# A two-hop graph attention kernel on one core: 8 of a hop's 14 lots of node rows processed in the hop's last step, two stores of the second product table on VectorE, 32 early gathers

## The chip, the cores and the metric

One core of a Trainium2 chip runs the whole kernel in one launch. The metric is the device time of an execution in microseconds (us), taken as the median of several runs. One further execution was recorded by the hardware profiler; "the trace" is that record, and its times count from its first instruction.

## The reference

There are N = 12500 nodes with rows of D = 64 floats, E = 212500 directed edges `(src, dst)` of 64 types, and a 128x64 matrix W. Two hops follow each other, and a layer norm ends the work:

```
a_input = concat(emb[head], emb[tail]);  e = leaky_relu(sum((a_input @ W) * rel[type]), 0.2)
alpha   = softmax of e over the edges of one head
emb     = normalize(segment_sum(alpha * emb[tail], head) + emb);  res = 0.5 * res + emb     (twice)
out     = layernorm(x + res)
```

## The kernel before

The nodes stand in 98 blocks of 128 rows, and 7 blocks make a lot, so there are `NS = 14` lots of `NG = 7` blocks. The kernel first sorts the edges by head on VectorE (VectorE's compare and swap lines 361 to 384; meanwhile TensorE and ScalarE make the first product tables `PT`, `PTlo`, that is lines 279 to 296 and 519 to 530). It adds one link per node, so that each node has one, and cuts the sorted list into `CHUNKS` = 1760 chunks of 128 links; 32 chunks (`CG`) make a group, 55 groups (`NGRP`) a hop.

A hop has two blocks of code, with all engines meeting between two blocks.

**The first block (names `s2`)** runs 56 steps. Step g computes the logits of group g and the weighted sums of group g - 1. For each chunk GpSimd gathers 128 tail rows of the table in DRAM into `G[:, p, u, 128:192]` (line 721; p is the parity of the group, so two groups fit). VectorE writes one-hot rows into `G[:, p, u, 0:128]` (line 840) and reduces products of TensorE to logits (line 850). Then the softmax of the group runs through short instructions (lines 831 to 874), ScalarE scales the gathered rows (line 814, `sc_ok`), TensorE multiplies them with the one-hot rows (line 785, `y_ok`), and VectorE adds each chunk's 65x128 result into the accumulator `acc` at a column read from a register (line 891, `acc_ok`); each add waits for the one before it. GpSimd may gather chunk u of group g only when ScalarE has scaled that chunk of group g - 2 (line 719). The step 55, the last, has no logits: only the sums of group 54. Every engine executes its own instructions in the order written.

**The second block (names `s3`)** turns `acc` into new node rows, lot by lot. TensorE transposes seven blocks of `acc` into PSUM (`rows`, line 983). VectorE's `gather` divides the sums by the weights' sum (lines 1108 to 1110) and adds the old rows, which SyncE loads (line 1113, `e_in`); ScalarE squares (line 1031 in hop 0; line 1042, seven instructions, in the final hop); VectorE's `sum_up` reduces and clamps (lines 1118, 1119; no reduction in the final hop); ScalarE takes the root (line 1035); VectorE's `unit` divides (lines 1123, 1124), which counts `e_new`. VectorE's order is gather(g), unit(g - 1), sum_up(g).

In hop 0 the second block also makes the product table of hop 1, for which TensorE and ScalarE have an order written out by hand in `table_work`. Per lot t it holds, on TensorE: `turn` (transposes, line 993), `product` (f32, line 1003), `first_off` (line 1009) and `second_off` (line 1015); on ScalarE: `turned_out` (`eTn`, line 1061), `high` (line 1065), `middle` (`midn` and the upper half of `PT`, lines 1071, 1072) and `low` (`PTlo`, line 1076). In the flow the order is product(t), turn(t+1), second(t-1), first(t); product(t) waits for `low` of lot t - 2. Up to two of these items follow each lot's `rows`. SyncE writes the new rows to the table of hop 1 in DRAM, VectorE clears `acc` (line 1166) and writes a mix for the residual (line 1170). As soon as all rows are in DRAM, GpSimd makes `EARLY[1]` = 48 gathers of hop 1 (line 118).

In the final hop the second block adds the residual and the layer norm: `center` (lines 1129 to 1131; it waits for the rows of the lot and for `res`, which SyncE loads behind the 14 lots), ScalarE's squares with accumulation (line 1050), `spread` (line 1135), root (line 1055), `normal` (lines 1139, 1141), and the store of `out` (line 958).

The old and new node rows stand in `G[:, :, :, 0:128]`, the place of the one-hot rows; `rows_of` says where.

Of the kernel before, what the change touches and what calls it, by code (L numbers as in the profile page):

```python
# [6 lines left out]
def gnn_kernel(nc, x, src, dst, etype, rel, W, out):  # L7
# [3 lines left out]
    L = 128  # L11
    N, D = x.shape
    E = src.shape[0]
# [35 lines left out]
    with ctx:  # L49
# [53 lines left out]
        EARLY = [24, 48]  # L103


        spots = G[:, :, :, :].rearrange("l p u w -> l (p u) w")

        def rows_of(b0, b1):
            assert b0 // (NB // 2) == (b1 - 1) // (NB // 2)
            side = b0 // (NB // 2)  # L110
            return spots[:, b0 - side * NB // 2:b1 - side * NB // 2, side * D:(side + 1) * D]
# [10 lines left out]
        with ExitStack() as s0:  # L122
# [88 lines left out]
            def _(sp):  # L211
# [7 lines left out]
                halves = ((0, NB // 2), (NB // 2, NB))  # L219
                for b0, b1 in ((0, NB // 2), (NB // 2, NB - 1)):  # L220
                    sp.dma_start(rows_of(b0, b1), x[b0 * L:b1 * L, :].rearrange("(b p) d -> p b d", p=L)).then_inc(xloads, 16)
                sp.dma_start(rows_of(NB - 1, NB)[0:N - (NB - 1) * L, 0, :], x[(NB - 1) * L:N, :]).then_inc(xloads, 16)
                sp.wait_ge(xloads, 48)
                for b0, b1 in halves:
                    sp.dma_start(tab[0].rearrange("(b p) d -> p b d", p=L)[:, b0:b1, :], rows_of(b0, b1)).then_inc(zrow, 16)
                sp.wait_ge(zrow, 32)
# [19 lines left out]
            def _(gp):  # L246
# [15 lines left out]
                gp.wait_ge(zrow, 32)  # L262
# [3 lines left out]
            def _(pe):  # L266
# [19 lines left out]
                pe.wait_ge(xloads, 48)  # L286
# [315 lines left out]
        NG = 7  # L602
        NS = NB // NG
# [13 lines left out]
        for hop in range(HOPS):  # L617
            final = hop == HOPS - 1
            hops = ExitStack()
            C0, G0 = hop * CHUNKS, hop * NGRP  # L620

            with ExitStack() as s2:
# [23 lines left out]
                psY = pb(s2, f"psY{hop}", [V, 8, L])  # L646
                block = s2.enter_context(nc.Block())
# [27 lines left out]
                def _(sp):  # L675
# [3 lines left out]
                    def step(g, p, k, logits, sums):  # L679
                        if not logits:  # L680
                            return
# [44 lines left out]
                def _(pe):  # L726
# [18 lines left out]
                    def step(g, p, k, logits, sums):  # L745
                        pq, q = 1 - p, g - 1
                        for u in range(CG):
# [28 lines left out]
                            if u == 9:  # L776
# [3 lines left out]
                                nc.tensor.transpose(psL[:, 256:256 + CG], arg[:, :], ident[0:CG, 0:CG]).then_inc(w_ok, 1)  # L780
                            for v in ((2 * (u - 12), 2 * (u - 12) + 1) if 12 <= u < 28 else ()):
# [7 lines left out]
                def _(act):  # L789
# [4 lines left out]
                    def step(g, p, k, logits, sums):  # L794
# [13 lines left out]
                        for v in range(CG):  # L808
# [5 lines left out]
                            nc.scalar.activation(wr[:, h, v % 16, 0:D], G[:, pq, v, L:L + D], ACT.Copy, scale=wS[:, pq, v:v + 1]).then_inc(sc_ok, 1)  # L814
                    steps(act, step)

                @block.vector
                def _(dve):
# [7 lines left out]
                    def step(g, p, k, logits, sums):  # L826
# [7 lines left out]
                        for u in range(CG):  # L834
# [66 lines left out]
            with ExitStack() as s3:  # L901
                res = sb(s3, f"res{hop}", [L, NB, D])
                agg = sb(s3, f"agg{hop}", [L, 2, NG, D])
                tmp = sb(s3, f"tmp{hop}", [L, 2, NG, D])
# [290 lines left out]
```

## Time and profile before

| | us |
|---|---|
| median of 3 runs | 5572.1 (5568.55 to 5572.51) |
| the profiled execution | 5581.3 |
| its span, first to last instruction | 5579.6 |
| busy: TensorE / VectorE / ScalarE / GpSimd | 3021.6 / 4062.0 / 1351.9 / 3363.5 |

The busy times are sums over the whole span, in which stages with different limits follow each other: the sort (to about 888 us), the first block of hop 0 (928 to 3147), the second block of hop 0 (3147 to 3276), and the same for hop 1 (3276 to 5475, 5475 to 5580). Times that are given below as "us after the block's start" count from the first SyncE instruction of that block.

### The profile page before, as it was taken

To read this page: it belongs to the slowest core of one execution; us is meant where nothing else is said; L and a number is where in the kernel's file an instruction comes from. 1 tells how busy PE (TensorE), PEld (TensorE's weight loads), DVE (VectorE), ACT (ScalarE), POOL (GpSimd) and SP (SyncE) were. 2 spreads that over 40 slices of the span, in tenths; PEclk is the share of its full clock that TensorE was granted. 3 is DMA by queue.
4 is the path that set the end of the run, shared out by engine and by line. 5 is a ranking of instruction groups with operands and counts; after the bars stand their busy time and mean duration, and the time that the engine had idled before them with its cause. 6 is when DMAs were issued, how large, how long until landed. Compare 5 with 4: busy or idle time off the path is not lost. (4 is left out here: it accounts for less than half of the span.)

```text
span 5579.6 us, 102626 instructions
## 1 busy us (share of the span) xinstructions
PE 3021.6 (54%) x23525; PEld 2376.2 (43%) x23525; DVE 4062.0 (73%) x14407; ACT 1351.9 (24%) x4964; POOL 3363.5 (60%) x3535
## 2 busy tenths in 40 slices
PE   4411102566665656566666676656666565656562
PEld 1211102445554545454544445444455444545451
DVE  8599996767676767777776657677767677776777
ACT  3333222121212222121212342212122221212125
POOL 0000004777777777777777267777777777777770
PEclk9955555777677767777777667777767777777775
DMA  2000002222222222222222432222222222222223
GB/s 65 0 0 0 0 0 68 55 54 55 54 55 54 55 54 54 55 51 54 54 55 54 80 79 55 54 54 54 55 54 54 54 53 55 51 58 51 55 50 70
DMA packets 260830, 276.45 MB, mean 50 GB/s; under 512 B 166797, under 2 KB 175213, under 8 KB 260454
## 3 DMA queue, kind: packets, MB, share of 16 engines
q0 software_dynamic: 112640, 115.57, 10.7%
q1 hardware_dynamic: 147814, 157.55, 9.4%
q14 instruction: 346, 2.83, 0.2%
q8 instruction: 30, 0.49, 0.0%
HBM read 256.78 MB, written 16.09 MB: 49 GB/s over the span
## 5 line engine op out<-in xcount | busy, mean ns | idle before, releaser
L721 POOL DMA_INDIRECT G<-rows,ixs x3448 | 3281.4, 952 | 1072.4 <-issue 1017.6
L891 DVE SCALAR_TENSOR_TENSOR acc<-acc,aS,psY 65x128 f32 x3520 | 1206.3, 343 | 818.4 <-PE psY L785 556.7
L736 PE MATMUL psX<-PT,oht 128*128 x3532 | 942.6, 267 | 1195.3 <-DVE logit L850 1050.1
L785 PE MATMUL psY<-G,wr 128*65 128x128 f32 x7040 | 1310.0, 318 | 174.2 <-DVE acc L891 149.7
L850 DVE CUSTOM_DVE_ANT_0 junk<-psX,G 128x192 f32<-128x192 f32 x3520 | 1157.7, 346 | 232.8 <-DMA G<-rows,ixs 190.2
L736 PEld LDWEIGHTS psX<-PT,oht 128*128 128x128 bf16 x3532 | 409.8, 116 | 1477.1 <-issue 1461.5
L785 PEld LDWEIGHTS psY<-G,wr 128*65 128x65 f32 x7040 | 914.8, 166 | 265.3 <-issue 227.0
L739 PE MATMUL psX<-v2lo,oht 128*128 128x128 bf16 x3532 | 951.6, 269 | 0.0
L738 PE MATMUL psX<-v,oht 128*128 128x128 bf16 x3532 | 949.9, 269 | 0.0
L737 PE MATMUL psX<-PTlo,oht 128*128 x3532 | 930.9, 264 | 0.1
L814 ACT ACTIVATE wr<-G,wS 128x64 f32<-128x64 f32 x3520 | 862.9, 334 | 0.0
L801 ACT ACTIVATE arow<-dec 1x32 f32<-1x32 f32 x110 | 25.1, 228 | 2892.3 <-DVE dec L870 2892.3
L118 POOL DMA_INDIRECT G<-rows,ixs x72 | 76.1, 1057 | 1003.6 <-DVE ixs L486 882.3
L840 DVE TENSOR_TENSOR G<-psI,offs 128x1024 f32<-128x1024 f32 x440 | 534.2, 1214 | 2.5
L739 PEld LDWEIGHTS psX<-v2lo,oht 128*128 128x128 bf16 x3532 | 441.6, 125 | 0.0
L737 PEld LDWEIGHTS psX<-PTlo,oht 128*128 128x128 bf16 x3532 | 413.1, 117 | 39.8
L738 PEld LDWEIGHTS psX<-v,oht 128*128 128x128 bf16 x3532 | 421.7, 119 | 0.0
L304 PE MATMUL psK<-identb,keys 128*128 128x128 bf16 x322 | 42.9, 306 | 566.8 <-DVEq L422 566.7
L304 PEld LDWEIGHTS psK<-identb,keys 128*128 128x128 bf16 x322 | 33.5, 158 | 578.5 <-DVEq L422 577.5
L823 DVE TENSOR_SCALAR oht<-tb,tcol 128x1024 bf16<-128x1024 bf16 x444 | 233.1, 525 | 56.4 <-DVE G L840 18.8
L850 DVE DVE_READ_ACCUMULATOR2_ANT logit<- 128x1 f32 x3520 | 273.6, 78 | 0.0
L377 DVE COPY_PREDICATED pay<-swap,pay 128x896 f32<-128x896 uint16 (+4 forms) x217 | 224.8, 1037 | 5.5 <-ACT held L556 0.4
(176 smaller groups left out, 2481.6 us busy)
## 6 DMA issues: line engine op xcount, KB each, us to landing
tb<-types_lin SPq DMA_DIRECT2D x222, 512.0 KB
G<-rows,ixs POOLq DMA_INDIRECT x3520, 2.4
G<-rows SPq DMA_DIRECT2D x28, 224.0 KB, 4.7
res<-rows SPq DMA_DIRECT2D x28, 224.0 KB, 4.8
mt<-marks_d SPq DMA_DIRECT2D x110, 48.1 KB
rows<-G SPq DMA_DIRECT2D x2, 1568.0 KB, 12.4
rows<-G SPq DMA_DIRECT2D x14, 224.0 KB, 3.2
rows<-res SPq DMA_DIRECT2D x14, 224.0 KB, 4.2
```

The lines of the kernel that those rows point to most:

```text
L377: last = nc.vector.copy_predicated(lo(pay), m, hi(pay))
L721: nc.gpsimd.indirect_dma_start(G[:, p, u, L:L + D], None, tab[hop], bass.IndirectOffsetOnAxis(ap=ixs[:, p, u:u + 1], axis=0)).then_inc(gat ...
L736: nc.tensor.matmul(x[:, 0:L], piece, PT[:, bass.ds(first, L)], start=True, stop=False)
L737: nc.tensor.matmul(x[:, 0:L], piece, PTlo[:, bass.ds(first, L)], start=False, stop=True)
L738: nc.tensor.matmul(x[:, L:2 * L], piece, v2[:, :], start=True, stop=False)
L739: nc.tensor.matmul(x[:, L:2 * L], piece, v2lo[:, :], start=False, stop=True).then_inc(x_ok, 1)
L785: nc.tensor.matmul(psY[:, v % 8, :], wr[:, v // 16, v % 16, :], G[:, pq, v, 0:L], start=True, stop=True).then_inc(y_ok, 1)
L814: nc.scalar.activation(wr[:, h, v % 16, 0:D], G[:, pq, v, L:L + D], ACT.Copy, scale=wS[:, pq, v:v + 1]).then_inc(sc_ok, 1)
L823: nc.vector.tensor_scalar(oht[:, piece, :, :].rearrange("t a e -> t (a e)"), tb[:, half, off:off + 8 * L], tcol[:, :], None, ALU.is_equal) ...
L840: link(nc.vector.tensor_tensor(G[:, p, u:u + 8, 0:L], psI[:, 0:L].unsqueeze(1).to_broadcast([L, 8, L]), offs[:, bass.ds(CG * g + u, 8)].un ...
L850: nc.vector.tensor_tensor_reduce(junk[:, u % 8, :], psX[:, u % 8, 0:L + D], G[:, p, u, :], 1.0, 0.0, ALU.mult, ALU.add, logit[:, p, u:u + ...
L891: nc.vector.scalar_tensor_tensor(spot, spot, aS[:, pq, v:v + 1], psY[:, v % 8, :], ALU.mult, ALU.add).then_inc(acc_ok, 1)
```

## The change

A lot's nodes are complete before the last group if their links all lie in the groups before it; the 8 first lots (`AL = 8`) are, by an assertion on the counts. The change has these parts.

1. The functions `rows`, `gather`, `square`, `root`, `square_sums`, `sum_up` and `unit` move out of the second block, and the last step of the first block calls them for lots 0 to 7, at the places `PE_AT`, `DVE_AT` and `ACT_AT`. Their PSUM place there is a part of `psX`. SyncE loads the 8 lots in that step. The second block processes lots 8 to 13.
2. `rows_of` puts blocks 0 to 55 into the half of `G` with parity 1 and the others into parity 0; the loads and stores of `x` at the start are in four pieces instead of two.
3. In the second block of hop 0 one item of `table_work` follows the `rows` of each lot from 8 on. For lots 2 to 13 VectorE stores the upper half of `PT` and `PTlo`, which ScalarE did; between those stores it clears `acc` in six pieces and makes the mix, two lots at a time, the last four lots behind the last store.
4. SyncE loads `res` in hop 0 behind the stores of the new rows, and in the final hop alternately with the lots.
5. `EARLY[1]` is 32 instead of 48.
6. `st` has 6 instead of 9 columns, `tmp` is no longer written by the layer norm's squares.

```diff
-        EARLY = [24, 48]
+        EARLY = [24, 32]
+        QUARTER = 4 * NG
         def rows_of(b0, b1):
-            side = b0 // (NB // 2)
-            return spots[:, b0 - side * NB // 2:b1 - side * NB // 2, side * D:(side + 1) * D]
+            q = b0 // QUARTER
+            side = q % 2
+            return G[:, 1 - q // 2, b0 - q * QUARTER:b1 - q * QUARTER, side * D:(side + 1) * D]
...
+        PE_AT = [9, 10, 11, 14, 17, 20, 23, 26]
+        DVE_AT = [9, 10, 12, 15, 18, 21, 24, 27]
+        ACT_AT = [3, 5, 7, 11, 15, 19, 23, 27]
...  SyncE, last step
+                            sp.wait_ge(y_ok, C0 + CG * (NGRP - 1))
+                            for n in range(AL):
+                                sp.dma_start(lot(n), tab[hop].rearrange("(b p) d -> p b d", p=L)[:, part(n), :]).then_inc(e_in[n], 16)
...  TensorE, last step, at place u, ahead of the chunk products of u
+                            if not logits and u in PE_AT:
+                                pe.wait_ge(acc_ok, C0 + CG * (NGRP - 1))
+                                rows(pe, PE_AT.index(u))
...  ScalarE, last step, behind the scaling of chunk v
+                            if not logits and v in ACT_AT:
+                                n = ACT_AT.index(v)
+                                (square_sums if final else square)(act, n)
+                                if n:
+                                    root(act, n - 1)
...  VectorE, last step, at place u, ahead of the adds of u (chunks 2(u-14), 2(u-14)+1)
+                            if not logits and u in DVE_AT:
+                                n = DVE_AT.index(u)
+                                gather(dve, link, n)
+                                if n >= 1:
+                                    sum_up(dve, link, n - 1)
+                                if n >= 2:
+                                    unit(dve, link, n - 2)
+                            if not logits and u == 30:
+                                sum_up(dve, link, AL - 1)
+                                unit(dve, link, AL - 2)
+                            if not logits and u == 31:
+                                unit(dve, link, AL - 1)
...  second block
-                    for g in range(NS):
-                        n = 0 if g < 3 else (1 if g % 3 == 0 else 2)
+                    for g in range(AL, NS):
+                        n = 1
                         yield g, order[at:at + n]
...  SyncE
                     for g in range(NS):
-                        sp.dma_start(lot(g), tv[:, part(g), :]).then_inc(e_in[g], 16)
-                    for g in range(NS):
-                        sp.dma_start(res[:, part(g), :], t0[:, part(g), :]).then_inc(r_in[g], 16)
+                        if g + AL < NS:
+                            sp.dma_start(lot(g + AL), tv[:, part(g + AL), :]).then_inc(e_in[g + AL], 16)
+                        if final:
+                            sp.dma_start(res[:, part(g), :], t0[:, part(g), :]).then_inc(r_in[g], 16)
...  ScalarE: middle and low
-                        nc.scalar.copy(midn[:, g % 2, :], psQ[0:T, g % 2, 0:NG * L])
-                        nc.scalar.copy(PT[T:2 * T, cols(g)], psQ[T:2 * T, g % 2, 0:NG * L]).then_inc(mid_new, 1)
+                        last = nc.scalar.copy(midn[:, g % 2, :], psQ[0:T, g % 2, 0:NG * L])
+                        if g < SHARED:
+                            last = nc.scalar.copy(PT[T:2 * T, cols(g)], psQ[T:2 * T, g % 2, 0:NG * L])
+                        last.then_inc(mid_new, 1)
...  VectorE, hop 0, behind its lots (SHARED = 2)
-                        link(nc.vector.memset(acc[:, :], 0.0))
...
+                        for g in range(SHARED, NS):
+                            dve.wait_ge(m2_new, g + 1)
+                            nc.vector.tensor_copy(PT[T:2 * T, cols(g)], psQ[T:2 * T, g % 2, 0:NG * L])
+                            dve.wait_ge(m3_new, g + 1)
+                            nc.vector.tensor_copy(PTlo[0:T, cols(g)], psQ[0:T, g % 2, 0:NG * L]).then_inc(p_new, 1)
+                            j = g - SHARED
+                            if j < 6:
+                                nc.vector.memset(acc[:, j * SIXTH:(j + 1) * SIXTH], 0.0)
+                            else:
...
+                                for m in range(2 * (j - 6), 2 * (j - 5) if j < 11 else NS):
+                                    dve.wait_ge(r_in[m], 16)
+                                    nc.vector.scalar_tensor_tensor(res[:, part(m), :], res[:, part(m), :], 2.5, lot(m), ALU.mult, ALU.add).then_inc(mix_ok, 1)
```

## Rows read from the trace of the kernel before

**Rows 1.** Costliest groups: line, tiles, count, busy us, mean ns, idle before, releasers
```profile
L721 POOL DMA_INDIRECT G<-rows,ixs x3448 | 3281.4, 952 | 1072.4 <-issue 1017.6
```

**Rows 2.** GpSimd in order of time: start us, us, line, tiles, [idle before, releaser]
```profile
3210.62 0.95 POOL L118 DMA_INDIRECT G<-rows,ixs  x1 [99.98 <-DMA rows<-G]
...
3271.15 0.95 POOL L118 DMA_INDIRECT G<-rows,ixs  x1 [0.30 <-issue]
3276.95 0.95 POOL L721 DMA_INDIRECT G<-rows,ixs  x1 [4.85 <-POOLq L901]
...
3310.50 0.95 POOL L721 DMA_INDIRECT G<-rows,ixs  x1 [13.52 <-ACT wr L814]
```

**Rows 3.** Windows: stretch, us, busy of PE, PEld, DVE, ACT, POOL, PEclk, DMA, GB/s
```profile
3127.00:3147.00 20.00, 12.52 (x64) 10.57 (x65) 11.01 (x32) 7.92 (x34) 0.00 (x0) 0.74 0.00 1
...
3241.00:3261.00 20.00, 19.34 (x45) 7.22 (x43) 0.00 (x0) 13.07 (x15) 15.13 (x16) 0.50 0.13 26
```

**Rows 4.** VectorE in order of time, last step of hop 0
```profile
3125.71 0.28 DVE L874 TENSOR_TENSOR arg<-lT,arg 32x128 f32<-32x128 f32 x1
3129.58 1.77 DVE L891 SCALAR_TENSOR_TENSOR acc<-acc,aS,psY 65x128 f32 x4 [3.59 <-PE psY L785]
...
3144.91 1.77 DVE L891 SCALAR_TENSOR_TENSOR acc<-acc,aS,psY 65x128 f32 x4 [0.20 <-DVE acc L891]
```

**Rows 5.** VectorE in order of time, second block of hop 0
```profile
3154.49 0.19 DVE L1123 RECIPROCAL st<-st 128x7 f32<-128x7 f32 x1
...
3155.26 0.61 DVE L1118 TENSOR_REDUCE st<-tmp 128x7 f32<-128x448 f32 x1
...
3157.73 0.19 DVE L1123 RECIPROCAL st<-st 128x7 f32<-128x7 f32 x1
```

**Rows 6.** TensorE in order of time: last step, then second block, hop 0
```profile
3126.35 0.29 PE L780 MATMUL psL<-ident,arg 32*128 32x32 f32 x1
...
3216.62 3.32 PE L1003 MATMUL psQn<-eTn,wqp 64*128 64x512 f32 x4 [0.22 <-ACT PTlo L1076]
3219.87 1.70 PE L993 MATMUL psEn<-ident,G 128*64 128x128 f32 x7
3221.50 0.95 PE L1015 MATMUL psQn<-midn,lessb 64*64 64x512 bf16 x2
...
3265.02 3.32 PE L1003 MATMUL psQn<-eTn,wqp 64*128 64x512 f32 x4 [0.22 <-ACT PTlo L1076]
```

**Rows 7.** ScalarE in order of time, end of that block and start of hop 1
```profile
3273.15 0.90 ACT L1076 CAST PTlo<-psQn 64x896 bf16<-64x896 f32 x1 [1.04 <-PE psQn L1015]
3276.32 0.27 ACT L790 COPY psI<-iota 128x128 f32<-128x128 f32 x1 [2.28 <-PEq L901]
```

**Rows 8.** Groups by line: count, busy us, mean ns, idle before
```profile
L850 DVE CUSTOM_DVE_ANT_0 junk<-psX,G 128x192 f32<-128x192 f32 x3520 | 1157.7, 346 | 232.8 <-DMA G<-rows,ixs 190.2 <-PE psX L739 18.5 <-DVE lT L857 16.9
...
L1110 DVE TENSOR_TENSOR agg<-psR,st 128x448 f32<-128x448 f32 x28 | 17.5, 624 | 1.0
...
L488 DVE CAST ix<-payO 128x1792 int32<-128x1792 f32 x1 | 1.1, 1093 | 0.0
```

**Rows 9.** DMA issues of the page: count, KB each, median us to landing
```profile
rows<-res SPq DMA_DIRECT2D x14, 224.0 KB, 4.2
```

**Rows 10.** SyncE in order of time, second block of the final hop
```profile
5475.62 14.24 SPq L948 DMA_DIRECT2D G<-rows  x14
```

**Rows 11.** VectorE in order of time, second block of the final hop
```profile
5479.65 0.62 DVE L1113 TENSOR_TENSOR G<-G,agg 128x448 f32<-128x448 f32 x1 [1.88 <-DMA G<-rows]
5482.12 0.17 DVE L1119 TENSOR_SCALAR st<-st 128x7 f32<-128x7 f32 x1 [1.85 <-ACT tmp L1042]
...
5494.52 0.63 DVE L1129 SCALAR_TENSOR_TENSOR res<-res,G 128x448 f32<-128x448 f32 x1 [9.72 <-DMA res<-rows]
...
5498.49 0.17 DVE L1135 TENSOR_SCALAR st<-st 128x7 f32<-128x7 f32 x1 [0.69 <-ACT tmp L1050]
...
5535.25 0.62 DVE L1129 SCALAR_TENSOR_TENSOR res<-res,G 128x448 f32<-128x448 f32 x1
```

More of the change, by code:

```diff
@@ L620, in gnn_kernel, with part, lot, rows @@
             C0, G0 = hop * CHUNKS, hop * NGRP
+            agg = sb(hops, f"agg{hop}", [L, 2, NG, D])
+            tmp = sb(hops, f"tmp{hop}", [L, 2, NG, D])
+            st = sb(hops, f"st{hop}", [L, 6, NB])
+            def part(g):
+                return slice(g * NG, (g + 1) * NG)
+            def lot(g):
+                return rows_of(g * NG, (g + 1) * NG)
+            sums_at = {}
+            def rows(pe, g):
+                if g >= 2:
+                    pe.wait_ge(nrow, hop * NS + g - 1)
+                for k in range(NG):
+                    b = g * NG + k
+                    last = nc.tensor.transpose(sums_at["in"](g)[:, k * V:(k + 1) * V], acc[:, b * L:(b + 1) * L], ident[0:V, 0:V])
+                last.then_inc(n_tr, 1)
@@ new lines, in square, with root, square_sums @@
+            def square(act, g):
+                act.wait_ge(nsq, hop * NS + g + 1)
+                nc.scalar.activation(tmp[:, g % 2, :, :], lot(g), ACT.Square).then_inc(nsum, 1)
+            def root(act, g):
+                act.wait_ge(nroot, hop * NS + g + 1)
+                nc.scalar.activation(st[:, 2, part(g)], st[:, 1, part(g)], ACT.Sqrt).then_inc(rooted, 1)
+            def square_sums(act, g):
+                act.wait_ge(nsq, hop * NS + g + 1)
+                for k in range(NG):
+                    b = g * NG + k
+                    last = nc.scalar.activation(tmp[:, g % 2, k, :], lot(g)[:, k, :], ACT.Square, accum_out=st[:, 3, b:b + 1])
+                last.then_inc(nsum, 1)
@@ new lines, in sum_up, with unit @@
+            def sum_up(dve, link, g):
+                dve.wait_ge(nsum, hop * NS + g + 1)
+                if not final:
+                    link(nc.vector.tensor_reduce(st[:, 3, part(g)], tmp[:, g % 2, :, :], AX.X, ALU.add))
+                nc.vector.tensor_scalar(st[:, 1, part(g)], st[:, 3, part(g)], 1.0e-24, None, ALU.max).then_inc(nroot, 1)
+            def unit(dve, link, g):
+                dve.wait_ge(rooted, hop * NS + g + 1)
+                link(nc.vector.reciprocal(st[:, 0, part(g)], st[:, 2, part(g)]))
+                nc.vector.tensor_tensor(lot(g), lot(g), over(0, g), ALU.mult).then_inc(e_new, 1)
@@ L959, in _ @@
                     if not final:
+                        for g in range(NS):
+                            sp.dma_start(res[:, part(g), :], t0[:, part(g), :]).then_inc(r_in[g], 16)
                         for g in range(NS):
@@ L977, in _ @@
                 def _(pe):
-                    def rows(g):
-                        if g >= 2:
-                            pe.wait_ge(nrow, hop * NS + g - 1)
-                        for k in range(NG):
-                            b = g * NG + k
-                            last = nc.tensor.transpose(psR[:, g % 2, k * V:(k + 1) * V], acc[:, b * L:(b + 1) * L], ident[0:V, 0:V])
-                        last.then_inc(n_tr, 1)
                     halves = (slice(0, 4 * L), slice(4 * L, NG * L))
@@ L1017, in _ @@
                     if final:
-                        for g in range(NS):
-                            rows(g)
+                        for g in range(AL, NS):
+                            rows(pe, g)
                     else:
@@ L1022, in _ @@
                             if g < NS:
-                                rows(g)
+                                rows(pe, g)
                             for kind, t in work:
@@ L1090, in _ @@
                             if g < NS:
-                                square(g)
-                                root(g)
+                                square(act, g)
+                                root(act, g)
                             for kind, t in work:
```

134 lines of the change are left out of this document (58 added, 76 removed).

## The prediction

> **What bounds the kernel now.** I read the costliest groups first. GpSimd issues 3448 gathers of 0.952 us with "issue" gaps of 1017.6 us in all, 0.30 each, so 1.25 us per gather and 40 us per group of 32 [rows 1]. In the loops of both hops that is the bound; a faster or slower loop on the other engines isn't touched by the change. What the change touches lies between the loops, so I then read GpSimd in order of time: it has nothing to do from the last gather of hop 0 to 3210.62, and hop 1's own gathers begin at 3276.95, when the second block is over [rows 2]. Whatever the last step and the second block take is therefore paid in full, once per hop, and the reader needs for each which engine ends it.
>
> *Last step.* The short softmax instructions end at 3125.99, then VectorE waits 3.59 us for the first products, and from 3129.58 to 3146.68 it adds 32 chunks, eight fours of 1.77 with 0.20 and more between them, 2.9 us of gaps in 17.1 [rows 4]. In the window 3127 to 3147 it shows 11.01 us of 20 busy [rows 3], but most of the gaps belong to adds that wait for one another, in order. VectorE ends this step.
>
> *Second block of hop 0.* 3146.68 to 3276.32, 129.6 us [rows 4, 7]. VectorE's lots are a part of it only: the table chain on TensorE and ScalarE ends it. Products start 6.91 us apart, (3265.02 - 3216.62) / 7 [rows 6], TensorE is busy 19.34 of 20 us at a granted clock of 0.50, the lower level of 1.2 GHz, and VectorE 0.00 in that window [rows 3].
>
> *Second block of the final hop.* VectorE waits 1.88 us for the first lot, 1.85 for squares and then 9.72 for `res`, whose loads stand behind 14 lots at 1.02 each (14.24 / 14) [rows 10, 11].
>
> **The change part by part.** A lot costs VectorE 3.24 us in hop 0 (3154.49 to 3157.73: unit, reduction, clamp, gather) and, without the reduction of 0.61 and its gap, 2.6 us in the final hop [rows 5].
>
> *Last step, hop 0.* Eight lots are 8 x 3.24 = 25.9 us on the engine that ends the step. What they fill is the wait of 3.59 us, and not all of it: the first gather needs `rows(0)`, which TensorE starts behind line 780 (3126.35 + 0.29 [rows 6]); with some 1.2 us for the seven small transposes (the seven of 128 rows took 1.70 [rows 6]), the gather starts 1.9 us after 3125.99. So 1.7 us are filled. At the end the adds of chunks 28 to 31 wait for ScalarE's scaling behind square(7) and root(6), and unit(7) for a root: 0.7 us, an estimate from the short waits in [rows 11]. 25.9 - 1.7 + 0.7 = **+24.9**. The bounds: all of the window's idle 9.0 us filled [rows 3] gives +16.9; nothing filled, +27. I take the near end, since the adds keep their order and their waits.
>
> *Second block, hop 0.* VectorE has six lots: the first lands 4.0 us after the start (5479.65 - 5475.62, the same load [rows 10, 11]), and 6 x 3.24 follow. `turn` of lot 0 can run at once, but ScalarE's `eTn` stands behind the root of lot 8, so product 0 starts at about 7.2; the transposes of lot 10 stand behind that product (3.32) on TensorE, which costs VectorE 2.3. The last rows are ready at 4.0 + 19.4 + 2.3 = 25.7. Product 2 waits for `eTn` and `PTlo` of lot 0 behind the last root, 0.9 each [rows 7]: 26.7. Product 3 follows an old period later: 33.6 (before, lot 3 came later because several lots' transposes and copies stood between).
>
> From there VectorE stores `PTlo`. The chain of a period is product (3216.62 to 3219.87, 3.25), turn (to 3221.50, 1.63), second (0.95) [rows 6], then the store, then the next product but one. No row shows a VectorE copy out of PSUM with 896 elements. With a PSUM source 192 elements took 0.346 us and 448 took 0.624 [rows 8]; on that line 896 are 1.1 us. Below, a copy within SBUF of 1792 elements took 1.093 [rows 8], so 0.55; above, twice 0.624, 1.25. I take 1.1, the rows with the same source. With 0.25 us for two hand-overs the period is 5.83 + 1.1 + 0.25 = 7.2 against 6.91: ScalarE's store took 0.90 [rows 7] in the same place, so the move of that store takes the chain to a slower engine, and the upper half of `PT`, which moves too, was never late. With the low end TensorE's own four pieces, 3.25 + 1.63 + 0.9 + 0.9 = 6.7, are the period. The Trainium skill (VectorE: DVE Perf Modes, "Why PSUM operands drop a tier") says that an fp32 operand in PSUM holds VectorE to one element per cycle; by it the low end falls away and the period is 7.2; no row here shows the copy itself.
>
> Product 13 then starts at 33.6 + 10 x 7.2 = 105.6. Before, from there to the end of the last `PTlo` were 9.03 us (3265.02 to 3274.05 [rows 6, 7]); without the `PT` store between and with the slower one, 8.3. Behind it now stand four mixes of 448 elements (0.62 each, the size of [rows 8]), 2.5, the landing of the last mix, 4.2 [rows 9], and the meeting of the engines, 2.27 as before [rows 7]. 105.6 + 8.3 + 2.5 + 4.2 + 2.3 = 122.9, so **-6.7** (-12 at a period of 6.7, -5 with 1.25 for the copy). Clearing `acc` in pieces and the other mixes lie in VectorE's free 5 us of each period. The early gathers start some 30 us into the block and 32 take 40: hidden, as 48 would be.
>
> *32 early gathers.* Before, hop 1 began with 16 gathers, and the 17th waited 13.52 us, to 3310.50, for ScalarE's scaling of group 0: 33.55 us after the start [rows 2]. Now 32 stand there, 32 x 1.25 = 40.0 us. The scaling comes at the same distance from the start, so **+6.5** (bounds: 0, and 16 x 1.25 = 20 if that wait stayed); the loop behind it is GpSimd's and gives nothing back.
>
> *Last step, final hop.* 8 x 2.6 = 20.8, less 1.7. On top: the first root needs a table load of ScalarE and VectorE's unit(0) meets it (about 1.3), the seven squares with accumulation take longer than the gather that follows (1.85 of waiting in [rows 11]; 0.7 here), and chunks 24 to 31 wait for scaling behind squares (2.5, from the same 1.85 and a four's 1.77). **+23.6**, between +12 and +26.
>
> *Second block, final hop.* `res` of lot 0 is now the second load: 4.03 + 1.02 = 5.05 after the start. Center to center then goes by ScalarE's squares, since no gather lies between: 5494.52 to 5498.49 and 0.1, 4.07 us [rows 11]. Center of lot 7 starts at 5.05 + 7 x 4.07 + 1.74 (the gather of lot 8 ahead of it) = 35.3; before, 5535.25 - 5475.62 = 59.6 [rows 10, 11]. From there both have the same six lots. **-24.3**, -20 if the interleaved loads come late.
>
> The start of the kernel (loads in four pieces) lies beside VectorE's sort; the code moved adds no instructions to the loops. Its cost there is taken as nothing, and up to 1 us if cover fails.
>
> Sum: 24.9 - 6.7 + 6.5 + 23.6 - 24.3 = **+24.0**. On the profiled 5581.3 that is 5605; the median stands 9.2 us lower, so I forecast 5572.1 + 24 less about 1 for register loads of the adds that the lots hide: 5595. The reason in one sentence: VectorE's lots move from places where another engine or a load set the end to a step where VectorE does.
>
> **The rivals.**
>
> *1. The lots fill the step's gaps.* If VectorE's 9.0 us of idle in 3127 to 3147 take lots in both hops, the terms are +16.9 and +12: 16.9 - 6.7 + 6.5 + 12 - 24.3 = +4, 5576, no change that can be told. For it: the busy share of 55% [rows 3]. Against it: behind 3129.58 the gaps are 0.4 us on average (2.9 in seven), each between two adds of a chain [rows 4], and lots stand at eight places only.
>
> *2. Faster: TensorE's clock rises in the table chain.* With rows out of the way TensorE's stream gets denser from product 2 on. At 2.4 GHz its pieces would halve: 1.63 + 0.82 + 0.47 + 1.1 + 0.25 = 4.3 per lot, 24 + 11 x 4.3 = 71 at product 13, 5.8 + 2.5 + 4.2 + 2.3 behind it: 86 instead of 129.6. The sum is then -13, 5559; it decides once the period falls below about 5.2. Against it: at 19.34 of 20 us busy the granted clock was 0.50 [rows 3], and the mix of instructions per lot stays. The Trainium skill (TensorE: Matmul & The Clock Gate, "What's actually happening") says that sustained work on TensorE lifts the clock to 2.4 GHz; by that rule this stretch would have been at the full level already, and the trace does not agree.
>
> *3. Slower still:* the missing 16 gathers cost their full 20 us: 5609.
>
> **How the numbers follow.** About 0.2% (11 us) is what a measurement of this kernel can tell from no change. Forecast 0.66 (5584 to 5606 by its own bounds), rival 1 0.14, rival 2 0.12, rival 3 0.04, and 0.04 for a gain I don't see. Slower is the forecast and rival 3: 0.70. Rival 1 is no change, with a little of rival 2: 0.15. Faster the rest: 0.15. The range reaches over most of rival 1 and to rival 3: 5566 to 5609.
>
> **What would show it.** Right: the step after the last logits of hop 0 lasts about 45 us from the last softmax instruction instead of 20.7; products from lot 4 on stand 7.1 to 7.2 apart at a clock of 0.50; a VectorE store from PSUM takes 1.1 us; four mixes and a write stand behind the last; hop 1's 33rd gather starts 40 us after its first without a wait; the final block's wait for `res` is about 5 us and its span 77 instead of 101. Wrong: products less than 6.7 apart, or VectorE's last step under 36 us.

## The result, and the profile after

The changed kernel takes 5583.65 us (median of 12 runs; without a disturbed run at 11279.62, which the comparison leaves out, 5580.78, from 5562.65 to 5593.69), the kernel before 5570.6 (12 runs, 5568.55 to 5572.51). The ratio is 1.0020, with a 95% interval of 1.0012 to 1.0028: 11 us slower. The forecast was +24, 5595. What also has to be explained is the spread, 31 us against 4. The profiled execution took 5577.31 us with a span of 5575.2. The profiled execution of before was some 10 us over its median: each gather of its loop took 3 ns more (952 ns against 949 after, [rows 1], times 3448 is 10 us). So spans can't be subtracted; stages can.

TensorE in order of time, end of the table chain of hop 0 (start us, us, line, tiles, [idle before, releaser]):
```profile
3226.94 3.32 PE L1095 MATMUL psQn<-eTn,wqp 64*128 64x512 f32 x4 [0.41 <-DVE PTlo L1228]
3234.04 3.32 PE L1095 MATMUL psQn<-eTn,wqp 64*128 64x512 f32 x4 [0.41 <-DVE PTlo L1228]
3237.29 1.70 PE L1085 MATMUL psEn<-ident,G 128*64 128x128 f32 x7
...
3241.14 1.74 PE L1095 MATMUL psQn<-eTn,wqp 64*128 64x512 f32 x4 [0.41 <-DVE PTlo L1228]
3242.81 0.95 PE L1085 MATMUL psEn<-ident,G 128*64 128x128 f32 x7
...
3258.70 1.74 PE L1095 MATMUL psQn<-eTn,wqp 64*128 64x512 f32 x4 [0.78 <-DVE PTlo L1228]
```
Products 4 to 8 stand 7.10 us apart. Product 9, at 3241.14, takes half the time of those of [rows 6], and from there they come 4.39 apart ((3258.70 - 3241.14) / 4). The windows show why; the clock is the last column but two:
```profile
3205.00:3225.00 20.00, 18.78 (x43) 7.42 (x43) 11.39 (x9) 7.39 (x9) 15.12 (x17) 0.50 0.37 64
3225.00:3245.00 20.00, 18.19 (x48) 6.78 (x47) 12.66 (x10) 9.04 (x11) 6.58 (x7) 0.60 0.07 14
3245.00:3265.00 20.00, 14.75 (x54) 5.93 (x55) 16.20 (x21) 10.53 (x12) 0.00 (x0) 0.91 0.54 108
```
0.50 is the lower level of 1.2 GHz; from 3241 to 3261 the stream runs at the upper, 2.4 GHz. Such a change in the midst of the chain is called a rise below. VectorE in the same stretch, the stores and what stands behind the last of them:
```profile
3211.51 1.08 DVE L1228 CAST PTlo<-psQn 64x896 bf16<-64x896 f32 x1 [2.70 <-PE psQn L1107]
...
3264.34 1.08 DVE L1228 CAST PTlo<-psQn 64x896 bf16<-64x896 f32 x1
3265.35 2.21 DVE L1237 SCALAR_TENSOR_TENSOR res<-res,G 128x448 f32<-128x448 f32 x4
```
The block ends where SyncE begins hop 1, 4.5 us after the last mix (3265.35 + 2.21):
```profile
3272.05 0.36 SPq L750 DMA_DIRECT2D tb<-types_lin  x1
```
GpSimd, from the first early gather into hop 1:
```profile
3193.75 0.94 POOL L122 DMA_INDIRECT G<-rows,ixs  x1 [87.63 <-DMA rows<-G]
...
3232.46 0.94 POOL L122 DMA_INDIRECT G<-rows,ixs  x1 [0.30 <-issue]
3272.68 0.94 POOL L801 DMA_INDIRECT G<-rows,ixs  x1 [39.28 <-POOLq L1003]
...
3312.90 0.94 POOL L801 DMA_INDIRECT G<-rows,ixs  x1 [0.30 <-issue]
```
VectorE in the last step of hop 0 (from the last softmax instruction), and at the end of the final hop's:
```profile
3120.56 0.28 DVE L964 TENSOR_TENSOR arg<-lT,arg 32x128 f32<-32x128 f32 x1
3122.48 0.17 DVE L677 TENSOR_SCALAR st<-psX 128x7 f32<-128x7 f32 x1 [1.64 <-PE psX L650]
...
3161.39 1.77 DVE L993 SCALAR_TENSOR_TENSOR acc<-acc,aS,psY 65x128 f32 x4 [1.15 <-PE psY L868]
...
3164.80 0.62 DVE L693 TENSOR_TENSOR G<-G,st 128x448 f32<-128x448 f32 x1
```
```profile
5493.48 1.77 DVE L993 SCALAR_TENSOR_TENSOR acc<-acc,aS,psY 65x128 f32 x4 [2.73 <-PE psY L868]
...
5496.24 0.62 DVE L693 TENSOR_TENSOR G<-G,st 128x448 f32<-128x448 f32 x1
5501.24 0.62 DVE L1184 SCALAR_TENSOR_TENSOR res<-res,G 128x448 f32<-128x448 f32 x1 [4.37 <-DMA res<-rows]
```
SyncE's queue in the final block, and center of lot 7 on VectorE:
```profile
5497.15 0.36 SPq L1046 DMA_DIRECT2D G<-rows  x1
...
5572.70 0.53 SPq L1067 DMA_DIRECT2D out_dram<-res  x1
```
```profile
5530.59 0.62 DVE L1184 SCALAR_TENSOR_TENSOR res<-res,G 128x448 f32<-128x448 f32 x1
```

| Stage | Before, us | After, us | Change | Forecast |
|---|---|---|---|---|
| Last step, hop 0 | 20.7 | 44.6 | +23.9 | +24.9 |
| Second block, hop 0 | 129.4 | 106.3 | -23.1 | -6.7 |
| Hop 1: first gather to the first of group 2 (the 17th before, the 33rd after) | 33.55 | 40.2 | +6.7 | +6.5 |
| Last step, final hop | 20.4 | 44.3 | +23.9 | +23.6 |
| Second block, final hop (first load to last store) | 101.5 | 75.6 | -26.0 | -24.3 |

The sum is +5.4: 5576 on before's median, and the execution took 5577.31. Four terms came out; the second block of hop 0 didn't.

### The profile page after: what moved, and what is told of

It reads as the page before. It is cut to its first block and busy times, and to the rows that moved or that the text cites. A ratio compares the mean times of both kernels' runs of the same rounds, so it can differ in the third digit from the quotient of the medians.

```text
span 5575.2 us, 102648 instructions
## 1 busy us (share of the span) xinstructions
PE 3001.2 (54%) x23518; PEld 2365.0 (42%) x23525; DVE 4091.1 (73%) x14436; ACT 1331.8 (24%) x4940; POOL 3352.7 (60%) x3535
```

## The experiments

Theory 1: VectorE's stores let TensorE's clock rise in the table chain. Theory 2: the lots moved out do. What was forecast, no rise, is what both have to beat. Every ratio is to the kernel before, run on the same chip.

**One part at a time.** *e1_scalar_stores*, the change without VectorE's stores:
```diff
-                SHARED = 2
+                SHARED = NS          # ScalarE stores every lot; VectorE clears acc whole, then mixes
```


> The changed kernel with one part undone: ScalarE again stores all of the table (both parts that VectorE had taken), VectorE clears acc in one piece and mixes at its end. Theory 1 (the VectorE stores let TensorE's clock rise in the table chain): the granted clock stays at 0.50 through the chain, products stand 6.9 apart to the last, the second block of hop 0 lasts about 114 us (129.6 before, 106.3 after), and the times lie close together at about 5583, within some 5 us, as those of the kernel before do. Theory 2 (the rise comes from the denser stream of TensorE that the lots moved out leave behind, whoever stores): the clock rises here too, products fall to about 4.2 apart for the rest of the chain, and the times scatter over 20 us or more with a median of 5575 or less.

5582.58 us (10 runs), ratio 1.0021 (1.0012 to 1.0031). Eight runs lie between 5580.11 and 5584.84, where theory 1 put all; two at 5558.80 and 5566.79. The first of those is the profiled one; its TensorE:
```profile
3191.75 3.32 PE L1095 MATMUL psQn<-eTn,wqp 64*128 64x512 f32 x4 [3.06 <-ACT PTlo L1155]
...
3198.66 1.74 PE L1095 MATMUL psQn<-eTn,wqp 64*128 64x512 f32 x4 [0.23 <-ACT PTlo L1155]
...
3243.72 1.74 PE L1095 MATMUL psQn<-eTn,wqp 64*128 64x512 f32 x4 [0.90 <-ACT PTlo L1155]
```
The clock rose at product 3 and stayed up. The stores are not needed for a rise, but without them it is rare.

*e2_stores_only*, the stores alone on the kernel before (its diff is that part of the change's).

> The kernel before with one part of the change alone: VectorE stores the upper half of PT and PTlo for lots 2 to 13; all lots stay in the second block, 48 early gathers. Theory 1 (the stores let the clock rise): in a part of the runs products fall from 7.1 to 4.4 apart towards the end of the chain; times scatter over 20 us, the median 5555 to 5575. Theory 2 (the lots moved out let it rise): clock 0.50 throughout, products 7.1 apart, four mixes and a write behind the last store: 2.1 us for eleven longer periods and some 6 behind them, 5578 to 5580, close together.

5581.03 (11 runs, 5568.45 to 5584.05), 1.0018 (1.0009 to 1.0027). Three runs lie at 5568 to 5576. In the profile products 2 to 13 are all at the low clock:
```profile
3204.65 3.32 PE L1005 MATMUL psQn<-eTn,wqp 64*128 64x512 f32 x4 [8.61 <-DVE PTlo L1177]
...
3268.56 3.32 PE L1005 MATMUL psQn<-eTn,wqp 64*128 64x512 f32 x4 [0.41 <-DVE PTlo L1177]
...
3284.43 0.94 POOL L721 DMA_INDIRECT G<-rows,ixs  x1 [18.02 <-POOLq L901]
```
So the stores cost some 13 us where the clock stays low, more than theory 2's sum (+8): here they stand behind all 14 lots on VectorE, and product 4 waits 8.61 us for the first of them. Hop 1's first gather waited 18.02 us after the last early one, 13 more than before, so rises can show in these times, up to 13 us. From product 4 on the products are 7.10 apart, as in the changed kernel, yet a rise is seldom. Neither theory holds as it was put.

*e3_48_early* (`EARLY = [24, 48]` in the changed kernel).

> The changed kernel with 48 early gathers in hop 1 as before, all else as changed. By the term +6.7 (hop 1's 33rd gather 40.2 us after its first against 33.55 before): 6.7 us below the changed kernel, median about 5577, hop 1's group 2 begins some 33.5 us after its first gather with a wait of about 13 us for ScalarE's scaling; scatter as wide as the changed kernel's. Rival (the wait for the scaling comes later, since the loop's other engines need the 40 us): no change, 5584. Another: 48 gathers reach past the end of the shorter block (60 us from about 3194, the block ends near 3272), where a rise of the clock would make it end earlier still: then 0 to 3 us of the gain are lost.

5568.29 (11 runs, 5561.89 to 5580.59), 1.0000 (0.9991 to 1.0009). Its profile:
```profile
3251.45 0.94 POOL L122 DMA_INDIRECT G<-rows,ixs  x1 [0.30 <-issue]
3282.11 0.94 POOL L801 DMA_INDIRECT G<-rows,ixs  x1 [29.72 <-POOLq L1003]
...
3315.99 0.94 POOL L801 DMA_INDIRECT G<-rows,ixs  x1 [14.07 <-ACT wr L897]
```
Hop 1's 17th gather, again the first of group 2, comes 33.9 us after the first, so 32 early gathers cost 6.3 and the term is right. The median fell by more; the moment of the rise scatters (in this execution it came at product 13 only), but that this is all of the rest isn't shown.

*e4_alternate*, on the kernel before, final hop alone:
```diff
                         sp.dma_start(lot(g), tv[:, part(g), :]).then_inc(e_in[g], 16)
-                    for g in range(NS):
-                        sp.dma_start(res[:, part(g), :], ...).then_inc(r_in[g], 16)
+                        if final:
+                            sp.dma_start(res[:, part(g), :], ...).then_inc(r_in[g], 16)
```
(In hop 0 the loads of `res` stay behind the lots; that part is left out here.)

> The kernel before with one part of the change alone: in the final hop's second block, the loads of res alternate with those of the lots. All lots stay in that block. By the wait of 9.72 us for res behind 14 lots, which is the only thing that this takes away: 9 to 10 us below the kernel before, about 5561, times close together, the wait for res gone. Rival (the interleaved loads come late for the lots, each lot now 2.04 us behind the last instead of 1.02): 0 to -5 us, with waits for a lot's load in their place.

5560.23 (11 runs, 5558.01 to 5563.23), 0.9983 (0.9974 to 0.9992): 9.3 us faster, the fastest of all the versions by its median. Center of lot 0 no longer waits (9.72 in [rows 11]):
```profile
5467.17 0.63 DVE L1116 TENSOR_TENSOR G<-G,agg 128x448 f32<-128x448 f32 x1 [2.11 <-DMA G<-rows]
5472.36 0.63 DVE L1132 SCALAR_TENSOR_TENSOR res<-res,G 128x448 f32<-128x448 f32 x1
```
*e5_final_only*, lots in the last step of the final hop alone (`AL = 8 if final else 0`, hop 0 as before).

> The changed kernel with lots in the last step of the final hop alone; in hop 0 the last step, the second block and the stores are as in the kernel before, with 48 early gathers. By the terms of the final hop as the trace of the changed kernel has them, +23.9 and -26: 2 us below the kernel before, about 5567.5, times close together, since hop 0's chain is that of before. Rival (the final hop gains nothing by the lots, only by res loaded earlier, and they cost their 24 in full): 5580 or more. If the times scatter over 15 us or more, the rise of the clock does not hang on anything changed in hop 0.

5571.42 (11 runs, 5568.54 to 5575.64) against 5572.56, 0.9999 (0.9990 to 1.0008). +23.9 and -26.0 nearly cancel. By e4, 9.3 us can be had by the loads of `res` alone, with no lot moved.

*after_again*, the changed kernel unaltered.

> The changed kernel once more, for a second profile and more times beside the others of this chip. If the clock of TensorE rises at another moment of the table chain from one execution to the next, the profile has the rise at another product than number 9, or none, and the time differs from 5577 by 2.7 us for each product that comes 7.10 instead of 4.39 us after the last; without a rise some 5593. If the rise belongs to the program, it stands at product 9 again and the time near 5577.

5579.92 (11 runs, 5569.27 to 5593.94), 1.0014 (1.0005 to 1.0023). The profile, of an execution of 5585.22:
```profile
3254.74 3.32 PE L1095 MATMUL psQn<-eTn,wqp 64*128 64x512 f32 x4 [0.40 <-DVE PTlo L1228]
3261.84 1.74 PE L1095 MATMUL psQn<-eTn,wqp 64*128 64x512 f32 x4 [0.40 <-DVE PTlo L1228]
3266.23 1.74 PE L1095 MATMUL psQn<-eTn,wqp 64*128 64x512 f32 x4 [0.78 <-DVE PTlo L1228]
```
Now the rise is at product 12, three later, and the time 7.91 longer; 3 x 2.71 is 8.1. That gives the size, and it fits the spread: one interval at the lower level costs 2.71 us, and the moment differs from execution to execution. The end of the block, from product 13 on, took 13.3 us in both profiles and 15.2 in e2's at the low clock (3268.56 to 3283.80). So without a rise: 5585.22 + 2.71 + 1.9 = 5590, and the four slowest of 22 runs are at 5590.64 to 5593.94, up to 4 us above it; the times of before beside them scatter over 5.4.

**What lets it rise.** *e7_gap_short* and *e8_gap_long* lengthen TensorE's idle in the kernel before, without VectorE:
```diff
-                        nc.scalar.copy(PTlo[0:T, cols(g)], psQ[...]).then_inc(p_new, 1)
+                        nc.scalar.copy(PTlo[0:T, cols(g)], psQ[...])
+                        nc.scalar.copy(junkn[:, 0:64], psQ[0:T, g % 2, 0:64]).then_inc(p_new, 1)   # e8: 768
```


> The kernel before with one small copy more on ScalarE (64 x 64, thrown away) between the store of PTlo and its release of the next product: TensorE's idle gap before each product grows from 0.22 to about 0.45 us, as with VectorE's stores (0.41), but VectorE stores nothing. If the gaps in TensorE's stream let its clock rise: in some of the runs the products fall to about 4.7 apart from some point on, the times scatter over 10 us or more, the fastest below 5565. If it is something else of VectorE's stores: clock 0.50 throughout, 8 to 12 periods longer by 0.22, about 5572, within 5 us.

> The same with a copy of 64 x 768: the gap before each product grows to about 1.0 us, the period to 7.7. If gaps let the clock rise, and longer ones sooner: nearly all runs show it, early in the chain, products then some 5.3 apart, median below 5570 in spite of 0.8 us more per period. If gaps don't matter: clock 0.50, 8 to 12 periods longer by 0.8, 5576 to 5580, within 5 us.

5573.27 (5568.15 to 5575.62), 1.0001 (0.9991 to 1.0010), and 5578.14 (5574.92 to 5581.48), 1.0010 (1.0001 to 1.0019). By the times neither gained, but both profiles have rises that come and go. In e7's:
```profile
3223.47 1.74 PE L1004 MATMUL psQn<-eTn,wqp 64*128 64x512 f32 x4 [0.33 <-ACT junkn L1078]
3228.08 1.74 PE L1004 MATMUL psQn<-eTn,wqp 64*128 64x512 f32 x4 [1.01 <-ACT junkn L1078]
3233.42 3.32 PE L1004 MATMUL psQn<-eTn,wqp 64*128 64x512 f32 x4 [0.33 <-ACT junkn L1078]
```
I took idle for the cause, and then filled it. *e10_filled* and *e15_after_product* do so in the changed kernel, with a transpose or with more of the product:
```diff
+                        if g >= 4:
+                            pe.wait_ge(nrow, NS)
+                            nc.tensor.transpose(psR[:, 0, 0:L], ident[:, :], ident[:, :])
+                            # e15: nc.tensor.matmul(psR[:, 0, 0:L], both, flat[:, 0:L], ...)
                         if g >= 2:
                             pe.wait_ge(p_new, g - 1)
```


> The changed kernel with its gap filled: from product 4 on TensorE transposes the identity once more (some 0.24 us, thrown away) while it waits for VectorE's store, so that the idle before each product falls from 0.41 to about 0.17 us; the period stays 7.10. Theory (idle gaps before the products let the clock rise at changing moments): no rise, products 7.1 apart at a clock of 0.50 to the last, the second block of hop 0 about 122 us, and the times close together near 5594, the changed kernel's slowest, which is the forecast on record. Rival (the rise comes from the longer period or the VectorE stores, and the gap is only beside it): times scatter from 5565 to 5594 as the changed kernel's.

> The changed kernel with its idle gap filled by 128 columns more of the product (some 0.47 us, thrown away) from product 4 on; everything else, VectorE's stores, lots and early gathers among it, as changed. If the clock stays low where TensorE's time is filled with the product and rises where it idles or transposes: clock 0.50 to the last product, some 7.15 us apart, nearly all times within 4 us of each other at 5593 to 5597, the forecast on record (a run in which it rises ahead of product 4 may come out faster). If the rise comes with VectorE's stores, with a period over 7 us or with the lots moved, whatever fills the gap: times scatter from 5562 to 5594 as before.

5575.0 (12 runs, 5562.30 to 5590.91), 1.0010 (0.9999 to 1.0021), and 5575.5 (12 runs, 5561.20 to 5592.07), 1.0009 (1.0000 to 1.0017). Both scatter as the changed kernel does. In e10's profile there is no idle before product 6, and the clock rises all the same; in e15's at product 13:
```profile
3214.30 3.35 PE L1098 MATMUL psQn<-eTn,wqp 64*128 64x512 f32 x4
3221.34 1.77 PE L1098 MATMUL psQn<-eTn,wqp 64*128 64x512 f32 x4
```
So idle before the product isn't needed for a rise, nor does it matter which of these two fills it. *e12_transpose_more*, *e13_product_more* and *e16_transposes_more* put the same lines (one transpose, one product, two transposes, from product 7) into the kernel before.

> The kernel before with one transpose of the identity more (0.24 us, thrown away) ahead of each product from number 7 on, and nothing else: TensorE's idle goes from 0.22 to nothing, the products stand 7.03 apart instead of 6.91, VectorE stores nothing. If it is the time between products that lets the clock rise (6.91 never did, 7.02 to 7.6 did): a rise in some of the runs, the fastest 5 us or more below 5571. If idle time or VectorE's stores are needed: clock 0.50, 7 periods longer by 0.12, about 5572, within 3 us of each other.

> The same with 128 columns more of the product itself (64 rows, some 0.47 us) in place of the transpose: products about 7.27 apart, no idle, and the share of product in TensorE's work goes up instead of down. If the time between products decides: a rise in some of the runs, times scatter over 5 us or more. If it is the lighter mix of work (more transposes, or idle) that lets it rise: clock 0.50, 5573 to 5574, close together.

> The kernel before with two transposes of the identity more ahead of each product from number 7 on: no idle, products some 7.1 apart, as far as with 128 columns more of the product, which left the clock at 0.50. If transposes in place of the product let it rise: in some of the runs products fall to about 4.9 apart, times scatter over 5 us or more, the fastest below 5565. If idle time or the lots moved out are needed: 5571 to 5573, within 4 us.

5570.32, 1.0001 (0.9992 to 1.0010); 5569.51, 1.0000 (0.9991 to 1.0009); 5571.02, 0.9999 (0.9991 to 1.0008). In e12's and e13's profiles the clock stays at 0.50, at 6.87 and 7.09 us per product. e16's profile taught most:
```profile
3218.60 3.35 PE L1007 MATMUL psQn<-eTn,wqp 64*128 64x512 f32 x4
3225.68 1.77 PE L1007 MATMUL psQn<-eTn,wqp 64*128 64x512 f32 x4
...
3247.89 1.77 PE L1007 MATMUL psQn<-eTn,wqp 64*128 64x512 f32 x4 [0.36 <-ACT PTlo L1080]
```
```profile
3265.98 0.94 POOL L118 DMA_INDIRECT G<-rows,ixs  x1 [0.30 <-issue]
3271.78 0.94 POOL L721 DMA_INDIRECT G<-rows,ixs  x1 [4.85 <-POOLq L901]
```
The clock rose at product 8, the chain ended some 13 us sooner (product 13 at 3247.89 instead of 3218.60 + 6 x 7.05; two expectations below say 16 and 17, more than these rows give), and the execution took 5570.94: nothing gained. Hop 1's first gather follows the last early one by 5.80 us, as (within 0.01) in the kernel before (3271.15 and 3276.95, [rows 2]) and in e4, e7, e8, e9, e11 and e14. **With 48 early gathers GpSimd ends the block of the kernel before, not the table chain.** Where the 5.80 stands, times can't show a rise; the expectations above, which took them as evidence, were wrong on that.

*e17_before_32*, `EARLY = [24, 32]` in the kernel before, uncovers its chain.

> The kernel before with 32 early gathers in hop 1 instead of 48, and nothing else. With 48, hop 1's first gather follows the last early one by 5.8 us in every profile of the kernel before and of those made from it, even in one where the table chain ended 16 us sooner: the early gathers end the block there, and a faster chain can't show in the time. With 32 they end 20 us sooner and the table chain ends the block. If the clock rises in the chain of the kernel before too, in some executions, and the gathers only hid it: times scatter over 10 us or more, from about 5562 to 5578. If it never rises without the rest of the change: 5576 to 5578 (6.5 us for the 16 gathers missing at hop 1's start), within 4 us of each other, as all of before.

5574.74 (11 runs), 1.0003 (0.9994 to 1.0012): nine runs at 5572.44 to 5578.75, two at 5557.35 and 5562.46. The profile of one of the nine: no rise, and hop 1's first gather waits for the block's other engines instead of following its own.
```profile
3268.98 0.94 POOL L721 DMA_INDIRECT G<-rows,ixs  x1 [22.91 <-POOLq L901]
```
ScalarE, its last store and the start of hop 1:
```profile
3267.18 0.90 ACT L1076 CAST PTlo<-psQn 64x896 bf16<-64x896 f32 x1 [1.04 <-PE psQn L1015]
3268.36 0.27 ACT L790 COPY psI<-iota 128x128 f32<-128x128 f32 x1 [0.28 <-PEq L901]
```
So the rise isn't the change's own. By the times it comes in the chain of before too, in 2 of 11 runs (in e1 in 2 of 10), and the early gathers hid it there.

**Towards a better version.** On top of e4: *e9_gap_early* (e8's copy behind lots 0 to 5 alone), *e11_gap_mid* (half of it, lots 0 to 8), *e18_best_try* (e17's 32 gathers, e16's transposes) and *e14_halves* (`PTlo` of lots 5 to 13 stored by ScalarE and VectorE at once, mixes between).

> The kernel before with res loaded between the lots in the final hop (which gave -9.3), and the long idle gap (ScalarE's copy of 64 x 768, thrown away) behind the stores of lots 0 to 5 alone. If a gap lifts the clock and the short gaps of the rest (0.90 us at 4.51 us per product) then keep it up: products 4.5 apart from about product 7, gain 7 x 2.4 less 4 to 5 for the copies: 5548 to 5552 where it rises, 5566 where it doesn't. If the clock falls back as soon as the long gaps end: 5563 to 5566, close together.

> The same with a copy of 64 x 384 (about 0.5 us) behind the stores of lots 0 to 8. If it rises and stays up: 5545 to 5556, with a scatter of 10 us and more by the moment of the rise. If it comes and goes as with the two lengths that were tried: 5560 to 5564.

> The kernel before with res loaded between the lots in the final hop (-9.3), 32 early gathers (+6.5) and two thrown-away transposes ahead of each product from number 7 on. In the one profile of that chain with 48 gathers the clock rose at product 8 and stayed up, the last product 17 us sooner. If it rises so in most executions: 5548 to 5556, below all kernels so far. If it rises at a moment that changes, or not at all in some: scatter from 5550 to 5569 with a median near 5560, no better than the loads of res alone (5560).

> The kernel before with res loaded between the lots in the final hop (-9.3), and PTlo of lots 5 to 13 stored in halves, 512 columns by ScalarE and 384 by VectorE at the same time, acc cleared in two pieces and the mixes between, none behind the last store. The store then ends before TensorE's own pieces do: products some 6.7 apart, shorter than before. At a clock of 0.50: 1 to 2 us below 5560. If a time between products other than 6.91 lets the clock rise on this side too: products down to 4.1 apart, times between 5540 and 5560, scattering. If only longer times do: 5558 to 5560, close together.

5562.47 (0.9985, 0.9976 to 0.9994), 5563.11 (0.9987, 0.9978 to 0.9996), 5567.07 (0.9995, 0.9986 to 1.0004) and 5565.09 (0.9993, 0.9984 to 1.0002): none beats e4's 5560.23. In e18 one run of 11 shows the rise, at 5550.68; it happens to be the profiled one.

| Chain | Between products at 1.2 GHz, us | Idle before a product | Stores of lots 2 on | Runs with a rise, by the times |
|---|---|---|---|---|
| changed kernel (both sets) | 7.10 | 0.41 | VectorE | 18 of 22 (below 5590) |
| e10, e15 | 7.03, 7.09 | none | VectorE | 19 of 24 (below 5589) |
| e3 | 7.10 | 0.40 | VectorE | at least 8 of 11 (below 5571) |
| e2 (all lots in the second block) | 7.10 | 0.41 | VectorE | 3 of 11 (below 5580) |
| e1, e17 | 6.91 | 0.22 | ScalarE | 4 of 21 |
| e18 | 7.05 (from e16) | none | ScalarE | 1 of 11 |

These are the chains that end their block. The counts are rough: a rise at product 13 is worth 2 us, less than the scatter (e15's profiled execution, 5589.00, has one and isn't counted). e1 and the changed kernel differ in the stores, and in the clearing and mixing that go with them: with the lots moved out, this part of the change makes the rise frequent. Without them it doesn't: e2 has the same stores and the same 7.10 and 0.41, and 3 of 11. So the frequent rise takes the stores together with something of the rest of the change, and not the 32 early gathers (e3). By what means is open. The stores (e2), the lots moved out (e1) and the time between products (e18) don't do it by themselves, and idle before the product isn't needed (e10, e15). That idle helps is not excluded: e7, e8, e9 and e11, which lengthen it, each show a rise in their one profile, and the profiles of before, e4, e5 and e17, with 0.22, show none from product 2 on.

## Why the prediction was wrong

- **Last steps, +24.9 and +23.6:** right, +23.9 each. Lots fill none of VectorE's gaps but the first (1.64 is left of 3.59, [rows 4]), and the four's waits on TensorE behind ScalarE's squares (2.73) are as foreseen. Rival 1 is refuted.
- **Second block, hop 0, -6.7: the step that failed.** Until product 8 it holds: product 3 at 32.8 us after the start (33.6), stores from PSUM 1.08 to 1.09 (1.1), a period of 7.10 (7.2), four mixes of 2.21 (2.5) and a write behind the last. The store's 1.08 for 896 elements, as long as 1792 took within SBUF [rows 8], agrees with the Trainium skill's rule on PSUM operands (VectorE: DVE Perf Modes, "Why PSUM operands drop a tier"), which the prediction used. What failed is "a clock of 0.50" to the end; the prediction's own sign of being wrong, products less than 6.7 apart, came at product 9. By the rows, 4 intervals at 2.71 and 1.9 at the end are 12.7 of the 16.4 missing. Another 2.0 are the "meeting of the engines" of 2.27: landing and meeting took 4.5 (3267.56 to 3272.05) and not 6.5, since before most of the 2.27 was a wait for GpSimd. The rest is small: product 3 came 0.8 sooner, and ten periods were 0.1 shorter. Without a rise the term would have been some -10, and the whole +18, 5589.
- **Why the clock was misjudged.** The argument against rival 2 was one stretch of one execution at 0.50 [rows 3], and before's narrow spread seemed to say that this is how it always runs. e16 and e17 show that the early gathers ended the block and hid whatever TensorE did. [rows 2] had it: hop 1's gather 5.80 us after GpSimd's own last one, while ScalarE was done at 3274.05 [rows 7] and could have gone on some 2 us sooner (in e17 it went on 0.28 after its store). "The table chain ends it" was wrong by 2 us in place, and it kept from being seen that the chain can end 13 us sooner (e16). In the changed kernel the early gathers are done at 3233.4, which uncovers the chain, and its stores and lots together make the rise frequent. Rival 2 had the rise, with a chance of 0.12, but from the start and for another reason: e1 has the stream that is denser with the lots moved out, and a rise in 2 of 10 runs. In fact it mostly comes late, so that its price lies between 0 and 30 us. That the time still lies inside the range is luck: the range reached down for rival 1, which didn't happen. What makes the clock rise when it does stays open.
- The Trainium skill (TensorE: Matmul & The Clock Gate, "What's actually happening") has sustained work lift the clock. Here it stayed at 0.50 through the whole of before's chain, from 3216.62 to 3265.02 [rows 6], and with 18.78 of 20 us busy in the window from 3205 after; then it rose at product 9 in one execution and 12 in another; the measurement decides.
- **32 early gathers, +6.5:** right (+6.7, and 6.3 by e3). **Second block, final hop, -24.3:** right (-26.0); center of lot 0 starts 4.1 us after the first load (5.05), center of lot 7 33.4 us after it (35.3).

## What to carry to other kernels

Before a chain is called the bound of a block, ask which engine's last instruction the next block really follows, at a fixed distance: two ends within 2 us hide each other, and a narrow spread of times says nothing about the hidden one. A granted clock read in one execution can be a draw, as it was here; where it decides tens of microseconds, price both levels and let the range and the chances hold both. When a change in several parts comes out even, time the parts: here the one that pays (the loads of `res`, -9.3) needs none of the others.

## What had not been expected of the hardware

In e14 five early gathers took 1.82 to 2.61 us instead of 0.94, each beside a burst of three or two mixes on VectorE:
```profile
3241.54 0.94 POOL L118 DMA_INDIRECT G<-rows,ixs  x1 [0.30 <-issue]
3242.79 2.60 POOL L118 DMA_INDIRECT G<-rows,ixs  x1 [0.31 <-issue]
```
```profile
3242.90 1.68 DVE L1185 SCALAR_TENSOR_TENSOR res<-res,G 128x448 f32<-128x448 f32 x3
```
In the kernel before, where all 14 mixes follow each other, five gathers beside them took 1.26 to 1.30:
```profile
3221.16 7.58 DVE L1170 SCALAR_TENSOR_TENSOR res<-res,G 128x448 f32<-128x448 f32 x14
```
```profile
3223.45 1.30 POOL L118 DMA_INDIRECT G<-rows,ixs  x1 [0.30 <-issue]
```
e14's five come to 6.6 us more on GpSimd, which ends the block; e4 has the 1.8 of the kernel before, and the difference of 4.8 is what e14's median stands above e4's (4.9). In e14's two longest gathers the addition, 1.66 and 1.67, is as long as the burst beside them, 1.68; in before it is 0.36, though a gather there meets as many mixes. The Trainium skill (SBUF — State Buffer, "SBUF: two separate sides") tells of a pair of ports, shared by VectorE and GpSimd, that one of them holds for a whole instruction while the other waits; the rows of e14 fit that, those of before less well, and no run here isolates it. The other surprise is the clock itself: the same program, 7.10 us per product, changes level at product 9 in one execution and at product 12 in another.
